# A small vision transformer on eight cores: layer-norm scale and shift in rows, router on VectorE, image mask as contracted rows

### What is the reference?

```python
def _ln(x, g, b):
    m = jnp.mean(x, axis=-1, keepdims=True)
    v = jnp.mean((x - m) ** 2, axis=-1, keepdims=True)
    return (x - m) * jax.lax.rsqrt(v + LN_EPS) * g + b

# h: (64, 37, 192): patch embedding (768 -> 192), class token, position
h = h + attention1(_layernorm(h))            # 8 heads of 96, with position bias
hidden_states = _layernorm(h)                # the block below is added to h
normed = _ln(hidden_states, g1, b1)
scores = sigmoid(einsum('bld,d->bl', normed, Wr) + br)
_, idx = top_k(-scores, 6)                   # the 6 lowest scores of each image
q, kk, v = (normed @ Wq + bq), (normed @ Wk + bk), (normed @ Wv + bv)   # 12 heads of 16
attn_out = softmax(q kk^T / 4) v @ Wo + bo   # used only in the 6 routed rows
w = scores / (sum(scores) + 1e-6)
pooled = einsum('bl,bld->bd', w, normed)
mix_out = (normed + scores[..., None] * pooled[:, None, :]) @ Wm + bm
merged = where(attn_mask[..., None], attn_out, mix_out)
h2 = hidden_states + merged
ffn = gelu(_ln(h2, g2, b2) @ W1 + bf1) @ W2 + bf2                       # 192 -> 768 -> 192
out = h + h2 + ffn
```

### Which lines change?

- The scale and shift vectors g1, b1, g2, b2 and the router weights are loaded as rows copied to all partitions (`ln_rows`), and VectorE applies them before the transpose: (h - mean) * g into `centred`, then times rstd plus b. ScalarE's two activations per group after each transpose become one copy.
- The sum of variance and epsilon moves from GpSimd to VectorE; GpSimd raises the inner factor first, alone.
- The router is one VectorE instruction with a sum along the row; its two matmuls per group go.
- The rank is no longer summed in an instruction of its own; both counts go straight to the comparisons. Pooled sums no longer get scale and shift on GpSimd.
- The image mask of the second attention is no longer a matmul of its own; keys and queries get three more contracted rows.
- `sel_t` and `attn2` are filled with zeros up to 96 partitions, and `scatter` contracts 96 instead of 18.
- The first attention's probabilities are written over its exponentials. The written order of all engines is changed in many places; a Gelu table load is brought about by `wake()` ahead of `gelu(0)`, and three of the 18 zero matmuls ahead of the second part of the first group's tokens (`fill(3)`) stand later, ahead of `sum_rel`.

```diff
+            sp.dma_start(ln_rows[:], a["ln_rows"]).then_inc(ld_rows, 16)
+            sp.dma_start(k2_t[EC:], a["key_image"]).then_inc(ld_apart2, 16)
+            sp.dma_start(q2_heads[EC:], a["query_apart"]).then_inc(ld_apart2, 16)
...
+            for x, gain, add in ((0, 1.0, EPS), (1, 1.0 + EPS, EPS * EPS)):
+                pool.memset(eps_gain[:, x:x + 1], gain).then_inc(eps_ready, 1)
+                pool.memset(eps_add[:, x:x + 1], add).then_inc(eps_ready, 1)
...
+            for x in (sel_t, attn2):
+                pool.memset(x[:], 0.0).then_inc(padded, 1)
...
             def ln2(g):
-                pool.wait_ge(mv2_done, g + 1)
-
-                n = rows_of(g)
-                pool.tensor_scalar(ve2[0:n, g, 0:1], mv2[0:n, g, 1:2], EPS, None, ALU.add).then_inc(ve2_done, 1)
-                pool.tensor_scalar(ve2[0:n, g, 1:2], mv2[0:n, g, 1:2], 1.0 + EPS, EPS * EPS, ALU.mult, ALU.add).then_inc(ve2_done, 1)
-                pool.wait_ge(ve2_done, 2 * g + 2)
-                pool.tensor_tensor(rstd2[0:n, g], ve2[0:n, g], power[0:n], ALU.pow).then_inc(rstd2_done, 1)
+                pool.wait_ge(ve2_done, g + 1)
+                n = rows_of(g)
+                pool.tensor_tensor(rstd2[0:n, g, 1:2], ve2[0:n, g, 1:2], power[0:n, 0:1], ALU.pow).then_inc(rstd2_done, 1)
+                pool.tensor_tensor(rstd2[0:n, g, 0:1], ve2[0:n, g, 0:1], power[0:n, 0:1], ALU.pow).then_inc(rstd2_outer, 1)
...
-            def gain_n2(g):
+            def copy_n2(g):
                 act.wait_ge(n2_turned, g + 1)
-                if g == 0:
-                    act.wait_ge(ld_vecs, 16)
-                for k in range(2):
-                    n = rows_of(g)
-                    act.activation(n2_t[0:EC, g, k, 0:n], x_bank(g, EC, k * GT, n), ACT.Identity, bias=b1[:, k:k + 1],
-                                   scale=g1[:, k:k + 1]).then_inc(n2t_ready, 1)
+                n = rows_of(g)
+                act.copy(n2_t[0:EC, g, :, 0:n], x_bank(g, EC, 0, 2 * n).rearrange("p (k t) -> p k t", k=2)).then_inc(n2t_ready, 2)
...
             def exp_score(g):
                 act.wait_ge(z_done, g + 1)
                 if g == 0:
                     act.wait_ge(br_ready, 1)
-                n = rows_of(g)
-                act.activation(score_e[0:n, g:g + 1], x_bank(g, n, Z_AT, 1), ACT.Exp, bias=br_neg[0:n], scale=-1.0).then_inc(score_exp, 1)
...
+            def copy_selected(g):
                 act.wait_ge(gather_done, g + 1)
-                for k in range(2):
-                    act.activation(nsel_t[:, g, k], x_bank(g, EC, GATHER_AT + k * SELS + GB, GS), ACT.Identity, bias=b1[:, k:k + 1],
-                                   scale=g1[:, k:k + 1]).then_inc(nsel_ready, 1)
+                act.copy(nsel_t[:, g], x_bank(g, EC, GATHER_AT, 2 * SELS).rearrange("p (k s) -> p k s", k=2)[:, :, GB:]).then_inc(nsel_ready, 2)
...
+            def copy_n3(g):
                 act.wait_ge(n3_turned, g + 1)
-                for k in range(2):
-                    n = rows_of(g)
-                    act.activation(n3_t[:, g, k, 0:n], x_bank(g, EC, 2 * GT + k * GT, n), ACT.Identity, bias=b2[:, k:k + 1],
-                                   scale=g2[:, k:k + 1]).then_inc(n3t_ready, 1)
+                n = rows_of(g)
+                act.copy(n3_t[:, g, :, 0:n], x_bank(g, EC, 2 * GT, 2 * n).rearrange("p (k t) -> p k t", k=2)).then_inc(n3t_ready, 2)
...
+            copy_n3(0)
+            copy_attn2(2)
+            copy_n3(1)
             keep_unrouted(2)
+            wake()
             gelu(0)
-            copy_attn2(2)
-            gain_n3(1)
+            copy_n3(2)
             gelu(1)
-            gain_n3(2)
             gelu(2)
...
+                if g == 0:
+                    dve.wait_ge(eps_ready, 4)
+                    dve.wait_ge(ld_rows, 16)
+                dve.wait_ge(mv2_done, g + 1)
+                dve.scalar_tensor_tensor(out=ve2[0:n, g], in0=eps_gain[0:n], scalar=mv2[0:n, g, 1:2], in1=eps_add[0:n], op0=ALU.mult, op1=ALU.add).then_inc(ve2_done, 1)
+                dve.scalar_tensor_tensor(out=centred[0:n, g], in0=h2[0:n, g], scalar=mv2[0:n, g, 0:1], in1=ln_rows[0:n, 0],
+                                         op0=ALU.subtract, op1=ALU.mult).then_inc(centred2_done, 1)
 
             def ln2(g):
                 dve.wait_ge(rstd2_done, g + 1)
-                standardise(g, nn2, h2, mv2, rstd2[0:rows_of(g), g, 1:2], nn2_ready)
+                dve.wait_ge(centred2_done, g + 1)
+                n = rows_of(g)
+                dve.scalar_tensor_tensor(out=nn2[0:n, g], in0=centred[0:n, g], scalar=rstd2[0:n, g, 1:2], in1=ln_rows[0:n, 1],
+                                         op0=ALU.mult, op1=ALU.add).then_inc(nn2_ready, 1)
+
+            def router(g):
+                dve.wait_ge(nn2_ready, g + 1)
+                n = rows_of(g)
+                dve.scalar_tensor_tensor(out=z_terms[0:n, g], in0=nn2[0:n, g], scalar=1.0, in1=ln_rows[0:n, 2], op0=ALU.mult, op1=ALU.mult,
+                                         accum_out=z[0:n, g:g + 1]).then_inc(z_done, 1)
...
-                                         op0=ALU.is_lt, op1=ALU.mult).then_inc(less_done, 1)
+                                         op0=ALU.is_lt, op1=ALU.mult, accum_out=n_less[0:n, g:g + 1]).then_inc(less_done, 1)
                 dve.scalar_tensor_tensor(out=tied[0:n, g, 0:n], in0=row, scalar=own_score, in1=cst("lower", n)[:, 0:n],
-                                         op0=ALU.is_equal, op1=ALU.mult).then_inc(tied_done, 1)
+                                         op0=ALU.is_equal, op1=ALU.mult, accum_out=n_tied[0:n, g:g + 1]).then_inc(tied_done, 1)
                 dve.wait_ge(less_done, g + 1)
                 dve.wait_ge(tied_done, g + 1)
-                dve.tensor_tensor_reduce(out=junk[0:n, g, 0:n], in0=less[0:n, g, 0:n], in1=tied[0:n, g, 0:n], scale=1.0, scalar=0.0,
-                                         op0=ALU.add, op1=ALU.add, accum_out=rank[0:n, g:g + 1]).then_inc(rank_done, 1)
-                dve.wait_ge(rank_done, g + 1)
-                dve.tensor_scalar(sel[0:n, g, GB:], cst("slot", n), rank[0:n, g:g + 1], None, ALU.is_equal).then_inc(sel_ready, 1)
-                dve.tensor_scalar(unrouted[0:n, g:g + 1], rank[0:n, g:g + 1], float(SEL), None, ALU.is_ge).then_inc(unrouted_ready, 1)
+                dve.tensor_scalar(sel[0:n, g, GB:], cst("slot", n), n_less[0:n, g:g + 1], n_tied[0:n, g:g + 1], ALU.subtract, ALU.is_equal).then_inc(sel_ready, 1)
+                dve.tensor_scalar(unrouted[0:n, g:g + 1], n_less[0:n, g:g + 1], n_tied[0:n, g:g + 1], float(SEL), ALU.add, ALU.is_ge).then_inc(unrouted_ready, 1)
...
+                dve.tensor_scalar(ve3[0:n, g:g + 1], mv3[0:n, g, 1:2], EPS, None, ALU.add).then_inc(ve3_done, 1)
+                dve.scalar_tensor_tensor(out=centred[0:n, g], in0=h3[0:n, g], scalar=mv3[0:n, g, 0:1], in1=ln_rows[0:n, 3],
+                                         op0=ALU.subtract, op1=ALU.mult).then_inc(centred3_done, 1)
 
             def ln3(g):
                 dve.wait_ge(rstd3_done, g + 1)
-                standardise(g, n3, h3, mv3, rstd3[0:rows_of(g), g:g + 1], n3_ready)
+                dve.wait_ge(centred3_done, g + 1)
+                n = rows_of(g)
+                dve.scalar_tensor_tensor(out=n3[0:n, g], in0=centred[0:n, g], scalar=rstd3[0:n, g:g + 1], in1=ln_rows[0:n, 4],
+                                         op0=ALU.mult, op1=ALU.add).then_inc(n3_ready, 1)
...
-            def router(g):
-                pe.wait_ge(n2t_ready, 2 * g + 2)
-                n = rows_of(g)
-                for k in range(2):
-                    mm = pe.matmul(x_bank(g, n, Z_AT, 1), n2_t[0:EC, g, k, 0:n], w_r[:, k:k + 1], start=(k == 0), stop=(k == 1))
-                mm.then_inc(z_done, 1)
 
             def score_row(g):
                 pe.wait_ge(score_ready, g + 1)
+                pe.wait_ge(n2t_ready, 2 * g + 2)
                 n = rows_of(g)
                 pe.transpose(x_bank(g, GT, ROW_AT, n), score_col[0:n, g:g + 1].broadcast_to([n, GT]), ident[0:n, 0:n]).then_inc(row_done, 1)
...
-                    pe.wait_ge(mask_ready, 2)
-                n = rows_of(g)
-                pe.matmul(y_bank(g, HS, 0, 2 * GT), ident_r[:], apart2[:], start=True, stop=False)
+                    pe.wait_ge(ld_apart2, 32)
+                n = rows_of(g)
                 for k in range(2):
                     mm = pe.matmul(y_bank(g, HS, k * GT, n), q2_heads[:, g, k].rearrange("p h q -> p (h q)"), k2_t[:, g, k, 0:n],
-                                   start=False, stop=(k == 1))
+                                   start=True, stop=True)
                 mm.then_inc(s2_done, 1)
...
+            fill(3)
             warm_up()
-            fill(3)
+            tokens(0, 0)
             fill(2)
-            tokens(0, 0)
-            fill(3)
             tokens(0, 1)
             tokens(1, 0)
             tokens(1, 1)
             tokens(2, 0)
             tokens(2, 1)
             turn_n1(0)
+            turn_n1(1)
+            fill(3)
```

(133 more changed lines are left out.)

180 lines of the change are left out of this document (72 added, 108 removed).

### What does the profiler show before the change?

One profiled execution on the slowest core, in us unless ns is written; L12 is line 12 of the kernel. 1 busy time (PEld: TensorE's weight loads), 2 busy tenths in 40 slices (PEclk: granted clock), 3 DMA queues, 4 the chain that ended last, 5 costly groups with the idle time before them and its releaser, 6 DMA issues.

```text
span 92.7 us, 1835 instructions; the slowest of 8 cores (92.4 to 92.7 us)
## 1 busy us (share of the span) xinstructions
PE 87.3 (94%) x643; PEld 76.8 (83%) x643; DVE 47.6 (51%) x137; ACT 48.4 (52%) x163; POOL 27.2 (29%) x66
## 2 busy tenths in 40 slices
PE   5999999699999999999999999999999998999960
PEld 4887996399979989997999997979785985899940
DVE  0000368991998899971334667578486370320110
ACT  2200036797632999996814552855617279271500
POOL 7000022107300000000044949826527980500000
PEclk9999999999999999999999999999999999999998
DMA  1979999815799970000000000000000000001011
GB/s 17 295 155 270 254 230 224 186 49 91 139 275 240 237 251 11 0 0 0 0 0 0 7 0 0 0 0 0 11 0 0 0 0 7 0 0 37 0 37 25
DMA packets 3786, 7.07 MB, mean 76 GB/s; under 512 B 1001, under 2 KB 2257, under 8 KB 3778
## 3 DMA queue, kind: packets, MB, share of 16 engines
q1 hardware_dynamic: 3474, 6.69, 30.6%
q10 hardware_dynamic: 304, 0.27, 1.0%
HBM read 6.62 MB, written 0.34 MB: 75 GB/s over the span
## 4 chain that ended last, share of the span: by engine, by line
PE 71%; ACT 15%; DVE 9%; issue 1%; DVEq 0%
PE pair L964 11%; ACT logits L523 8%; PE pair L1263 7%; PE pair L1132 7%; PE pair L1275 7%; PE pair L1004 7%; PE pair L1119 3%; PE pair L1177 2%; PE pair L1170 2%; PE pair L1194 2%; PE pair L1246 2%; PE pair L1233 1%; PE pair L1057 1%; ACT L610 1%; PE pair L1002 1%
## 5 line engine op out<-in xcount | busy, mean ns | idle before, releaser
L964 PE MATMUL pair<-warm 128*32 128x128 f32 x58 | 10.3, 341 | 1.1 <-DVE warm L859 1.1
L964 PEld LDWEIGHTS pair<-warm 128*32 128x32 f32 x58 | 7.5, 139 | 2.9 <-DVE warm L859 1.0
L523 ACT ACTIVATE logits<-logits,neg_rowmax 111x111 f32<-111x111 f32 (+1 forms) x24 | 8.8, 371 | 1.5 <-DVE neg_rowmax L753 1.5
L1263 PE MATMUL pair<-qk,w_ff 96*128 96x111 f32 (+1 forms) x72 | 8.7, 275 | 0.0
L1263 PEld LDWEIGHTS pair<-qk,w_ff 96*128 96x128 f32 x72 | 8.5, 192 | 0.3 <-ACT qk L587 0.3
L1132 PE MATMUL pair<-w_o,ctx_t 96*111 96x192 f32 (+1 forms) x48 | 8.7, 326 | 0.0
L347 POOL TENSOR_SCALAR ve<-mv 111x1 f32<-111x1 f32 (+1 forms) x3 | 0.7, 219 | 24.4 <-DVE mv L698 24.4
L1132 PEld LDWEIGHTS pair<-w_o,ctx_t 96*111 96x111 f32 (+1 forms) x48 | 7.3, 165 | 0.2
L610 ACT ACTIVATE x_t<-pair,vecs 128x111 f32<-128x111 f32 (+1 forms) x18 | 4.8, 346 | 4.8 <-PE pair L1263 4.8
L1275 PE MATMUL pair<-w_ff,x_t 128*111 128x192 f32 (+1 forms) x36 | 6.5, 330 | 0.3 <-ACT x_t L610 0.3
L1004 PE MATMUL pair<-w_tok,x_t 128*111 128x192 f32 (+1 forms) x36 | 6.6, 328 | 0.0
(11 more groups left out here) (162 smaller groups left out, 217.8 us busy)
## 6 DMA issues: line engine op xcount, KB each, us to landing
w_ff<-in_w_ff SPq DMA_DIRECT2D x2, 576.0 KB, 10.5
w_qk_a<-in_w_qk_a SPq DMA_DIRECT2D x2, 384.0 KB, 11.1
w_back<-in_w_back SPq DMA_DIRECT2D x1, 720.0 KB, 8.8
w_tok<-in_w_tok SPq DMA_DIRECT2D x2, 288.0 KB, 4.6
w_o<-in_w_o SPq DMA_DIRECT2D x1, 576.0 KB, 6.1
w_v_a<-in_w_v_a SPq DMA_DIRECT2D x1, 384.0 KB, 9.4
w_qk_b<-in_w_qk_b SPq DMA_DIRECT2D x2, 192.0 KB, 11.0
x_t<-in_x_t SPq DMA_DIRECT2D x2, 166.5 KB, 4.2
```

The costliest lines, as they stand in the source:

```text
L523: act.activation(exp1[0:n, u, at], logits[0:n, u, at], ACT.Exp, bias=neg_rowmax[0:n, u, j:j + 1], accum_out=den1[0:n, u, j:j + 1]).then_in ...
L964: pe.matmul(out[0:32, 0:128], warm[:], warm[:].unsqueeze(1).broadcast_to([128, 4, 32]), start=True, stop=True)
L1263: mm = pe.matmul(ff1_out(g, m), w_ff1[:, k, m * 128:(m + 1) * 128], n3_t[:, g, k, 0:n], start=(k == 0), stop=(k == 1))
```

### How fast was the old version?

| | us |
|---|---|
| median of 3 runs | 95.22 (94.82 to 95.28) |
| profiled execution, its own time | 94.63 |
| its span (slowest core) | 92.7 (cores 92.4 to 92.7) |
| PE / PE weight load busy | 87.3 / 76.8 |
| VectorE / ScalarE / GpSimd busy | 47.6 / 48.4 / 27.2 |
| share of the chain that ended last: PE, ACT, DVE | 71%, 15%, 9% |
| matmuls on zeros (L964), busy | 10.3 (58 of them) |
| loads | 7.07 MB in all |

### What did the forecast say?

The prediction took TensorE to bound the kernel from 42 us on. Its terms, 1.1 + 0.5 + 0.3 + 0.1 = 2.0 us off 95.2 us, gave 93.2 us, range 91.8 to 94.9 us.

### What happened to the run time?

Faster: a run takes 1.1% less time than it did.

The changed kernel takes 94.14 us (median of 6 runs) against 95.00 us; ratio 0.9885, 95% interval 0.9843 to 0.9927, so about 1.1 us faster. The forecast was 2.0 us.

What follows compares the result with a forecast made beforehand.

Steps and rivals of the forecast that it cites:

- Router and mask: TensorE's chain, three groups: dropping the router's matmuls and the separate mask matmul (about 0.10 us per group) saves 1.1 us together.
- Scatter padded with zeros: Scatter on TensorE: zero padding changes no streamed columns, so nothing was counted for it.
- Gelu table load: Before the first ff2: placing the 1.28 us load earlier and group 1's ff1 halves ahead of ff2 gains 0.5 us.
- shorter latencies: Each group's path: one copy for two activations and 230 ns less GpSimd work ahead of the power gain 0.1 us.
- Opening: Ahead of the first tokens' second part: three zero matmuls (0.77 us) move to where TensorE waits anyway, gaining 0.3 us.
- More passes on VectorE: Added passes and new orders make TensorE wait 0.8 us per group, giving 95.8 us; slower overall had chance 0.08.

### Why was the prediction right about the direction, and its gain almost twice the measured one?

The main cause of the gain is work taken off TensorE, which has next to no slack after the first attention: from the fourth value matmul to the last addition the profile lists only 0.7 us of waits of it for other engines before and 0.6 us after (slowest core). That part of the kernel went from 71.5 to 69.3 us on every core. Put back one at a time, matmuls of the router's shape cost 0.99 us, a scatter over 18 rows 0.70 us and a mask matmul 0.29 us: 1.98 of the 2.2 us. (They were put back into the changed kernel; that they cost the same in the old order, and that their costs add up, is not shown.) The main cause of the missing gain is the new order of the opening, the steps up to the value matmuls: with the old orders of TensorE, ScalarE and VectorE there, the changed kernel took 93.0 us (ratio 0.978) and not 94.1 us (ratio 0.989). On the slowest core the opening took back 0.8 us. Another 0.25 us were lost outside the span of the cores' instructions, by a cause that stays open.

- **Router and mask, forecast 1.1 us (0.8 and 0.3): right, a little low.** They cost 1.28 us when matmuls of their shapes were added again, 0.99 us for the router, which the chain's figure of 0.29 us for a step had at 0.8 us, and 0.29 us for the mask.
- **Scatter padded with zeros, forecast nothing: wrong.** The prediction counted streamed columns, and those are the same. Contracting 18 rows costs 0.70 us more for three scatters than contracting 96, and with 18 rows the weight loads stand idle for 0.24 us on either side of it. The Trainium skill, TensorEngine Tiling (Array Packing), Key Properties, says that changing the tiling mode drains TensorE; that the 18-row matmul is issued as a smaller tile is my reading of it and no run shows the mode. The idle 0.24 us on either side fits it.
- **Gelu table load, forecast 0.5 us by an earlier load and by ff1 of group 1 ahead of the first ff2: right about the second, wrong about the first.** The load did not come earlier: it went from 75.25 to 77.11 us, 0.35 us later counted from the fourth value matmul, right behind the last `keep_unrouted` in the kernel before and behind that and a copy of 0.18 us (`wake()`) in the changed one. What took it off the path is that TensorE now has 36 ff1 matmul instructions in a row (4.18 us) to do meanwhile; with the first ff2 put ahead again TensorE waited 1.70 us and the part behind the value matmuls grew by 1.9 us. That is not 1.9 us of gain over the kernel before, which had other steps of TensorE in that place and in which ff2's weight load waited 0.48 us. If the costs add up, only 0.24 us of the measured 2.2 us are left after router, scatter and mask for this term and for the shorter latencies together, of the 0.6 us forecast.
- **Opening, forecast 0.3 us of gain from fewer zero matmuls ahead of the tokens: the step that failed most.** It became a loss of 0.8 us. Two things do it. First, the earlier start bought nothing in the profiled executions. The first token matmuls start at 6.36 and not at 7.03 us (core 7), but TensorE then waits 0.9 us per core for token weights and images, against 0.4 us, and the second group's statistics begin at 12.9 us against 12.7 us (means over the cores). On the slowest core the waits were 0.79 us for the weights and 0.60 us for the second group's images, which landed at 11.05 us; how late they land differs from core to core, and the slowest core sets the time. Second, from the second group's statistics to the fourth value matmul every core takes 6.40 us and, with the old orders, 5.65 us. The first group's normalisation (0.73 us) now lies inside that stretch, and VectorE waits 0.44 us for the third group's power; with the old orders that normalisation is done ahead, and no step waits for a power within it. The loss lies in the orders of ScalarE and VectorE: with these two alone put back, VectorE's part of that stretch took 5.59 us again and not 6.35 us, but TensorE, left in its new order, then waited 1.30 us and nothing was gained. It is no single step: moving the weight split alone or the first group's normalisation alone left 6.40 us. The old order of TensorE alone kept the 6.40 us and lost clock on two of eight cores. Which of VectorE's and ScalarE's steps would be enough together was not tried.
- **More passes on VectorE, feared to cost 0.8 us per group: did not happen.** Its busy time rose from 47.6 to 52.0 us, and the part in which this lies became shorter by 2.2 us. (Three times 0.8 us on 93.2 us would also have been 95.6 us, not 95.8 us.)

With the opening's old orders the gain is 2.1 us, next to the 2.0 us forecast. That agreement would be luck: it is made of 0.70 us for the scatter that was forecast at nothing and of about 0.24 us where 0.6 us were forecast.

An appealing explanation of the opening's loss is the power for the third group, which takes 1.19 us beside VectorE's two-operand subtraction and 0.55 us otherwise. It is real, and the Trainium skill, GPSIMD Engine Reference, Specifications, says that GpSimd's SBUF interfaces are shared with VectorE and contend with instructions of two SBUF inputs; the trace agrees. But with the subtraction moved away the power took 0.54 us and the stretch was still 6.41 us. A slower instruction on the chain is not yet a cause.

### What carries over to other kernels?

Split the time at a milestone that all variants share: here the part behind it repeats within 0.07 us from core to core, so that effects of 0.3 us are read from one execution, while the whole time hides them in the landing of the first loads. Do not read the spread of the cores from one execution, though: here the profiled one of before had 0.3 us, where 1.2 us is the mean. Where TensorE is full, count its gaps as well as its columns: a small contraction between full ones can cost more than its columns, and zero rows may be cheaper. Matmuls on zeros before the first loads also hide how late these land; taking some away gained nothing here, as the work behind them then waited for its data.

### What did the hardware show that was not expected?

- An 18-row contraction between larger ones costs 0.23 us more than a 96-row one (0.70 us for three), with the same streamed columns; the weight loads on either side of it stand idle for 0.24 us.
- A wait of 1.24 us on TensorE, just behind the tokens, was followed, on two of eight cores, by a granted clock of 0.5 (1.2 GHz) from 20 to 22 us and 0.74 in the next window; core 2 had the same wait and kept its full clock. Over ten executions of that kernel 31 of 80 cores had a mean granted clock of 0.977 to 0.982.
- The same power on one column takes 0.55 us on GpSimd alone and 1.19 us when VectorE has begun a subtraction of two SBUF operands 0.16 us before. When the power began first, at 13.76 us against 13.88 us in the kernel before, it still took 0.55 us. With the opening's old orders, on one core, the second group's power took 1.24 us when the subtraction had begun 0.14 us before, and the stretch there was still 5.65 us.
